# A ternary feed-forward on two float16 parts instead of three bfloat16 ones, a padded router-bias product, and a new order of work on every engine

### Which function is being tuned?

```python
def _L2_ffn_ref(x, w1, w3, w2):          # HIDDEN = 682, D_MODEL = 256
    def ternary_quant(w):
        s = jnp.mean(jnp.abs(w))
        q = jnp.clip(jnp.round(w / s), -1.0, 1.0) * s
        return w + jax.lax.stop_gradient(q - w)
    w1q, w3q, w2q = ternary_quant(w1), ternary_quant(w3), ternary_quant(w2)
    h1 = jnp.einsum('bsd,hd->bsh', x, w1q)
    h3 = jnp.einsum('bsd,hd->bsh', x, w3q)
    g = jax.nn.silu(h1) * h3
    return jnp.einsum('bsh,dh->bsd', g, w2q)

# layer 1: the down-projection biases, weighted by the routing probabilities
eo = jnp.einsum('enj,ejh->enh', g, Wdown) + bdown[:, None, :]
out = jnp.einsum('ne,enh->nh', probs, eo)
```

### What was edited?

- The ternary stage keeps signs, x and g in float16, and x and g in two parts: a float16 rounding, and the float16 rounding of what is left. One VectorE operation makes the second part where three made the second and third. TensorE has 48 products of 128 columns and 12 of 256 for each block.
- The inner size is padded from 682 to 768 with zero weights, so all six tiles are 128 wide, and the two pairs of operations on 128 and 42 partitions in the second half of the gate become one each.
- g is scaled by -0.25/s1 instead of -s3, and the output by -4 s1 s2 s3 (in the program's order of scales) instead of -s2. This takes three more operations on single columns, once.
- The router-bias product uses 128 rows, 120 of them zero, instead of 8. Two buffers are cleared once, and the array handed in is larger by 120 rows.
- In stage 3 TensorE waits before the ranking product of a block until VectorE has finished the positions of the block before.
- The order strings of all five engines are new.

```diff
 ORDER = {
     "T": (
...
-        "YWXWXWXUSSSSTRXWXYXWSSXYTYSSXVXUTTYVXWXVYUXWXUXWYVXXVXXWYYWXWYXXXXYXXXXW61Y6YXY6XY06Y62062626110-1-1-321321032132415"
...
+        "WYWXWXUSSSSRWTXXYYXVXWSSSSTZTUXXVTXWYYVXUYXWXUXVYWXXVXYWXXYWXXYWXXYXWXXX16YY6X6X0Y6260YY62616012-1--1321313022132412"
...
-        bdn = sb("bdn", [8, 256])
+        bdn = sb("bdn", [128, 256])
...
-        u3.pT = [carve(128)[0:8] for _ in range(2)]
+        u3.pT = [carve(128) for _ in range(2)]
...
-        w5.sign = carve(2132).bitcast(BF16)
-        w5.w1 = w5.sign[:, 0:1364].rearrange("p (k n) -> p k n", k=2)
-        w5.w3 = w5.sign[:, 1364:2728].rearrange("p (k n) -> p k n", k=2)
-        w5.w2 = w5.sign[:, 2728:4264].rearrange("p (k n) -> p k n", k=6)
+        w5.w1 = carve(768, F16).rearrange("p (k n) -> p k n", k=2)
+        w5.w3 = carve(768, F16).rearrange("p (k n) -> p k n", k=2)
+        w5.w2 = carve(768, F16).rearrange("p (k n) -> p k n", k=6)
...
-        u5.xs = [carve(384).bitcast(BF16).rearrange("p (q k n) -> p q k n", q=3, k=2) for _ in range(2)]
-        u5.gs = [carve(1152).bitcast(BF16).rearrange("p (q k n) -> p q k n", q=3, k=6) for _ in range(2)]
+        u5.xs = [carve(256, F16).rearrange("p (q k n) -> p q k n", q=2, k=2) for _ in range(2)]
+        u5.gs = [carve(768, F16).rearrange("p (q k n) -> p q k n", q=2, k=6) for _ in range(2)]
...
                     t.wait_ge(S["m_mk"], b + 1)
+                    if b > 0:
+                        t.wait_ge(S["m_pos"], b)
                     p = room(3, "rk", b)
...
                             mt = 4 * c + m_
-                            M = 42 if mt == 5 else 128
                             for k in range(2):
-                                for q in range(3):
-                                    m = eng.matmul(p[0:M, m_ * 128:(m_ + 1) * 128], wm[:, k, mt * 128:mt * 128 + M], u.xs[b % 2][:, q, k],
-                                                   start=(k + q == 0), stop=(k + q == 3))
+                                for q in range(2):
+                                    m = eng.matmul(p[:, m_ * 128:(m_ + 1) * 128], wm[:, k, mt * 128:(mt + 1) * 128], u.xs[b % 2][:, q, k],
+                                                   start=(k + q == 0), stop=(k + q == 2))
...
                     for k in range(6):
-                        M = 42 if k == 5 else 128
-                        for q in range(3):
-                            m = eng.matmul(p[:, 0:256], u.gs[b % 2][0:M, q, k], w.w2[0:M, k, :], start=(k + q == 0), stop=(k + q == 7))
+                        for q in range(2):
+                            m = eng.matmul(p[:, 0:256], u.gs[b % 2][:, q, k], w.w2[:, k, :], start=(k + q == 0), stop=(k + q == 6))
...
-                        eng.activation(u.a[1][:, 0:128], p[:, 0:128], ACT.Silu, scale=u.sm[:, 16:17])
-                        eng.activation(u.a[1][0:42, 128:256], p[0:42, 128:256], ACT.Silu,
-                                       scale=u.sm[0:42, 16:17]).then_inc(freed(5, "h1", b, c)[0], 1)
+                        eng.activation(u.a[1][:, 0:256], p[:, 0:256], ACT.Silu, scale=u.sm[:, 16:17]).then_inc(freed(5, "h1", b, c)[0], 1)
...
-            def split(ap, hi, mid, lo, done):
-
-                eng.tensor_tensor(ap, ap, hi, ALU.subtract).then_inc(*v.mark())
-                v.settle()
-                eng.tensor_copy(mid, ap).then_inc(*v.mark())
-                v.settle()
-                eng.tensor_tensor(lo, ap, mid, ALU.subtract).then_inc(done, 1)
...
+                    if b < 2:
+                        eng.memset(u.pT[b], 0.0).then_inc(*v.mark())
+                        v.settle()
+                    eng.tensor_copy(u.pT[b % 2][0:8], bank(3, "pT", b)[0:8, 0:128]).then_inc(freed(3, "pT", b)[0], 1)
...
-                    split(xT, xs[:, 0], xs[:, 1], xs[:, 2], S["t_xs"])
+                    eng.tensor_tensor(xs[:, 1], xT, xs[:, 0], ALU.subtract).then_inc(S["t_xs"], 1)
...
-                    split(u.g[b % 2][:, cols], gs[:, 0, cols], gs[:, 1, cols], gs[:, 2, cols], S["t_gs"])
+                    eng.tensor_tensor(gs[:, 1, cols], u.g[b % 2][:, cols], gs[:, 0, cols], ALU.subtract).then_inc(S["t_gs"], 1)
...
-                        eng.scalar_tensor_tensor(g[:, 4, :], p[:, 0:128], sm[:, 17:18], u.a[1][:, 0:128], ALU.mult, ALU.mult)
-                        eng.scalar_tensor_tensor(g[0:42, 5, :], p[0:42, 128:256], sm[0:42, 17:18], u.a[1][0:42, 128:256],
+                        eng.scalar_tensor_tensor(g[:, 4:6, :].rearrange("p k n -> p (k n)"), p[:, 0:256], sm[:, 17:18], u.a[1][:, 0:256],
                                                  ALU.mult, ALU.mult).then_inc(freed(5, "h3", b, c)[0], 1)
...
```

More of the change, by code:

```diff
@@ L75 @@
     "T": (
[L76 to L87, removed]
@@ L88 @@
-        "YWXWXWXUSSSSTRXWXYXWSSXYTYSSXVXUTTYVXWXVYUXWXUXWYVXXVXXWYYWXWYXXXXYXXXXW61Y6YXY6XY06Y62062626110-1-1-321321032132415"
-        "324154153231421534235241543251342531-41245-450332152-401533724211354253421835014315223424517384525435143224598815+43"
-        "2513417501923841528323011234+4557124385984351+424132951527130+843524851432145530129213+13212473578415248403253512435"
-        "891834+5424235597213104+53288403542114232519157321831+48534254234113257507421539881+342541241353251984+3053184715425"
@@ L92 @@
-        "4252878793234+5389843754854+8984558+9788+9+9+"),
-    "V": (
[L94 to L113, removed]
@@ L114 @@
-    "A": (
[L115 to L128, removed]
@@ L129 @@
-    "G": (
[L130 to L133, removed]
-        "wywzvxyuzvyxwzuwAxvwyztyvzuxwvuyuzxuAvwtyxuzxwyvzxvwyzuvywuxzwuvyxtzyvAzxuwuxwvyyzuvxwzutvxyzxAwyzvuwxuvwyxvuzywuxzy"
-        "vwuwxzvyAxuzvyuxwzxwvuywxzyvAzyvzuyxwzwvvwyuzvyuxzAxwyzvwuuwxvyvxuwzuyxwzvuxyuzxyvzxAwyvzwvwuuyxvzyuxzAywxzuvwvxywzu"
-        "uvwxyvuxyzxzAyzyuzwxvuvwxwwvyzvyAzyzyzA"),
+        "eababaaabeacdbdacdbaadfdgdbdgehhhhgdcigdfhhhhgdibgZdjhhhgkhgdciafdhhhhegdbigdahhhjhdkcgiafdghhhdbhgdihghehgdjcghfdkh"
@@ new lines @@
+        "hhhdgibeigdacgjhhhhdkgifdhhhhegdbagihhdghcgdhjhhhhfkdiibedgajdghhkgdcghhfdhhhheidgbgihhhhdgjcdgkhhhhfdieigdbgjdhhhhg"
+        "kcagdhhlhhfeiigdbjdghkgdhhhcgdlihhhhedfimgdbjgdhhkghhdcgifdhhhhlgdiehgdhcjgdhhkgdfhhhhdigeidgcjgdhhhhkgdfhhhhdgeiidg"
+        "hhcjgdhhkdghfidhhhgedighdjgnkhhhhgfmighhhoooigjnhhghhgkhhhhopolmiiojnppkompopqlponpooomppolqnpwpmooowpnpqwpopoooplor"
+        "pqpwoomppnwolpqrpmoowpwpnooorplpmqnolpmoolpnqmpponolooppmnpqxoopolppoqpmoppnooxpoqlppomoonppoopqloompplonopxqppmoopo"
@@ new lines @@
+        "xpnqpxooppopxoqwpposoooppsstpqpttssppststtqtxrssttxuruuvvuvvrssssuuttssttyvszusuvtCvvtsruuttAussvvBuyuzttvvsAuututsC"
+        "ssvvvutBtvyszvuuvvurtsttCsvurAsuturssyvvsztBtssAurvvuCuttusytBvvzuvvttsusAttBsyuszvvusCuCtrtAvvsytuuzuyszvtsBsvtutvv"
+        "AuuBsrsAuCtyuCvvvzvtBtssursvyuAttruCsztBvussttvvuuAssvtBvyuuttzuvvrssAtssttCsyuzvvCuuttBvvsAuusyttzuCuvvvvAsstyutzss"
+        "uCttBuuvvAvvBuBuvCvyuuzvvIABJIIJJCKIIyKJzJKIIKCJJKADBKKEEFFEGFEGFEHFEGHEFFEHGEGFFEHHEGGFEFHHEGGFHHFEGGEFHHEGGFFEHFHE"
@@ new lines @@
+        "GGEFHFEGHEFHGEGFEHHFGGEFHHEGEGFFHFHEGEGFEHHFGGFEHEHFGGFEHEHFEGGFEHEHFGGFHHEGGFHHEGGFHFHGGHIHJIIJIJKIKJIJKKKILJJMOKII"
+        "LJMLJOMKKLNKPNMPQNRSSSSTQTOPLUNRMVPQSSSSTTORLLQSSUNTMSSRTOMVPLLSSUNVQPMTSSRTOSSNSSQPOTTLMURQSSVTNSSRLTOPUNVSSPUTQSSM"
+        "TORLMVSUMLLSSSTOTQVRNUSSLTMZPSSNOQPVMTRNSQSSSPTUNOMRLTQVSSPSSZNZZOTRTUMSSSSPOQTWTWRUQSSVNSSRTONSPWXTSSSPQOXVQRTTUXWX"
+        "WYWXWXUSSSSRWTXXYYXVXWSSSSTZTUXXVTXWYYVXUYXWXUXVYWXXVXYWXXYWXXYWXXYXWXXX16YY6X6X0Y6260YY62616012-1--1321313022132412"
@@ new lines @@
+        "3541504153231241532432154354213245531-1-423045543225-14153703122143425531248351431522434125438251455743322488119725+"
+        "43354155091023841273822115343+451523485983+411423554029125371+8435280412431554375229131+1032241358142248451334755352"
+        "988113+42243545952134+5703288124241533042151597132831+84354223114245755037421538984211534+41322315598+43053748122145"
+        "52848972335+4359887438874+485545598+7988+9+9+"),
+    "V": (
+        "yhaaababbayycabacbbaacbadeeceedbbbaceebeeaaeeeeaeeceedfeebefeeecgeedeeeeffeecageedbeeaebefcfeeeedeegeefcfieeideebgee"
+        "jjeefcfeedeeibgeffeeeceeeedgeeieefcfeejdeeigeeffeeecegdeeiffeeeeceegdeeeeffeeceeeedgfeeeefeedeegeeeeffeedeeeegeejffe"
+        "edeejgeejeefeefeegklmfnfopqklpmgqnprffqipoqigprkqrrplqmpnsqrrpoqkplqrzprqmpnrqjotirrpkqlsptqrpmqnprqouupkqrpsqjprqrl"
+        "tpmjnqrrspoqipuqtprqrkplimqnrsporqiprqjjrpuqkplqmpnjqorrspkrlqmrnpkqlipmqonprqrkprqsrplqmpojqnprrqosrrkplqmpiqprqnpr"
+        "qosrrpkjqpqlpmnqrprqorsprqittjpqipqklsrmjnpqrrrpqpqokpqlspqrmrtrrnpoqpqrpqpqprurrskqpluqpmnsqpqoprrqpqprrvrtwqxpsqvv"
+        "rrrwxwvxvwxvwxwsvtutxwxIJuKvvIywJyyyAwxBxKvvIwwxxvvCJwuxwvxyyyvGyuwwADxxEvvtBKFwwxxCvvDyyyIywwExxJvvKwAGxBFvwyyyyxAv"
+        "CwwDxxIvJGKyyyyutvEIwwxBxvvJwAxCvDFBwExKwvyyyxuvGwxvAFwwxCvxvyDyyywywxvEttBFAwxxvvCutBwxGGDvwxvyyyEAwxBvCwxCwyvwxFxv"
+        "DvEyyywDtFAEBGGxvywCxyyuwxAyFvyBvDwxuwExvvGwCxvwxvwwFxDyyyyuEABvxFvwxvwxCyAyyyDwxvvEwwBGxxvvwCGDxFvwxvyyyywAxEBwCGDx"
```

(54 more changed lines are left out.)

12 lines of the change are left out of this document (9 added, 3 removed).

### Where does the old version spend its time?

The page is one execution under the profiler, slowest core; times in us unless marked ns, Lnnn a source line. Parts: engine busy times, 40 slices in busy tenths (PEclk is TensorE's granted clock), DMA queues, the critical chain, the costliest instruction groups (busy, mean ns, idle before and its releaser), DMA issues.

```text
span 2071.8 us, 46041 instructions
## 1 busy us (share of the span) xinstructions
PE 1968.2 (95%) x16038; PEld 1533.0 (74%) x16038; DVE 1684.7 (81%) x4558; ACT 1276.6 (62%) x3230; POOL 779.6 (38%) x1160
## 2 busy tenths in 40 slices
...
GB/s 343 140 2 3 78 52 2 2 2 2 13 139 192 113 169 97 133 115 74 91 65 37 29 68 2 2 126 121 223 211 226 133 167 154 186 149 183 170 127 28
DMA packets 223518, 215.75 MB, mean 104 GB/s; under 512 B 25926, under 2 KB 197992, under 8 KB 222264
## 3 DMA queue, kind: packets, MB, share of 16 engines
...
...
HBM read 115.73 MB, written 96.99 MB: 103 GB/s over the span
## 4 chain that ended last, share of the span: by engine, by line
PE 50%; DVE 24%; POOL 8%; issue 7%; DMA 5%; ACT 3%; SPq 3%; DVEq 0%; POOLq 0%; ACTq 0%
PE pb L1135 3%; PE pb L1268 3%; PE pb L1158 3%; PE pb L1107 3%; PE pb L1091 3%; PE pb L1036 3%; PE pb L1009 3%; SPq L873 2%; PE pb L1216 2%; PE pb L1143 2%; PE pb L1150 2%; PE pb L1207 2%; PE pb L1277 2%; PE pb L1100 1%; DMA turn3k<-areaA 1%
## 5 line engine op out<-in xcount | busy, mean ns | idle before, releaser
L2462 POOL TENSOR_SCALAR sm<-sm 128x1 f32<-128x1 f32 x128 | 33.5, 262 | 457.9 <-DVE sm L1752 457.3
L1517 ACT ACTIVATE areaB<-i128h,workB 128x128 f16<-128x128 f16 x512 | 156.3, 392 | 0.9 <-DVE workB L1997 0.6
L1544 ACT ACTIVATE workA<-workA 128x128 f32<-128x128 f32 x256 | 99.5, 390 | 64.0 <-DVE workA L2044 63.8
L1680 ACT ACTIVATE workA<-pb,workA 128x128 f32<-128x128 f32 x256 | 113.8, 457 | 34.5 <-DVE workA L2343 33.0
L1325 PE MATMUL pb<-areaA,workA 128*128 128x256 f32 x512 | 121.7, 382 | 3.8 <-ACT workA L1671 3.7
L1091 PE MATMUL pb<-areaB 128*128 128x128 f32 x1024 | 124.7, 277 | 0.3 <-ACT workB L1507 0.3
L1135 PE MATMUL pb<-xT,areaA 128*128 128x128 f32 x1024 | 124.7, 276 | 0.0
L1135 PEld LDWEIGHTS pb<-xT,areaA 128*128 128x128 f32 x1024 | 119.6, 192 | 5.4 <-issue 5.3
L1469 ACT ACTIVATE areaA<-pb 128x512 f32<-128x512 f32 x192 | 104.9, 603 | 28.7 <-PE pb L1009 28.2
L1325 PEld LDWEIGHTS pb<-areaA,workA 128*128 128x128 f32 x512 | 95.0, 190 | 36.5 <-issue 13.6
L1158 PE MATMUL pb<-areaA,workA 128*128 128x256 f32 x512 | 120.4, 382 | 0.5 <-DVE x L1767 0.5
...
...
## 6 DMA issues: line engine op xcount, KB each, us to landing
...
workA<-turn SPq DMA_DIRECT2D x256, 64.0 KB, 2.0
...
workB<-turn3q SPq DMA_DIRECT2D x256, 64.0 KB, 2.2
...
workA<-turn3k SPq DMA_DIRECT2D x256, 64.0 KB, 2.2
...
```

The lines of the kernel that those rows point to most:

```text
L1517: m = eng.activation(u.far[:, g], i128h[:, :], ACT.Square, bias=u.at[b % 2][:, 8 * c + g:8 * c + g + 1])
L1544: m = eng.activation(u.P[i][:, h], u.P[i][:, h], ACT.Exp, accum_out=u.den[i][:, h:h + 1], bias=u.nm[i][:, h:h + 1])
L1680: m = eng.activation(u.P[i][:, h], p[:, h * 128:(h + 1) * 128], ACT.Exp, accum_out=u.den[i][:, h:h + 1], bias=u.nb[i][:, h:h + 1], scale=u ...
```

### What were the times without the change?

| | kernel before |
|---|---|
| median of 3 runs (lowest to highest) | 2076.62 us (2071.22 to 2077.8) |
| span of the profiled execution | 2071.8 us, 46041 instructions |
| PE (TensorE matmul) busy | 1968.2 us, 95%, 16038 instructions |
| PEld (TensorE weight load, overlaps PE) busy | 1533.0 us, 74% |
| DVE (VectorE) busy | 1684.7 us, 81% |
| ACT (ScalarE) busy | 1276.6 us, 62% |
| POOL (GpSimd) busy | 779.6 us, 38% |
| chain that ended last | PE 50%, DVE 24%, POOL 8%, issue 7%, DMA 5%, ACT 3%, SPq 3% |

### Did it help?

New time over old: 0.9746, so faster.

The changed kernel takes 2021.63 us (median of 4 runs, 2019.64 to 2026.97) against 2076.05 us for the kernel before on the same chip. The ratio is 0.9746, with a 95% interval of 0.9728 to 0.9764: 54.4 us faster, where 32.5 were forecast.

The account below looks back on a forecast made before the run. The prediction took TensorE to bound the ternary stretch. Removing a third of the products gives 24.6 + 11.9 = 36.5 us, less 4 us for neighbours' gaps, so 32.5 us and 2044 us, range 2024 to 2060 us.

Parts of the forecast that it names:

- That the ternary products are bound by TensorE and that two-byte parts of either type cost the same: Ternary products, 1296 to 1432 us: TensorE busy throughout and the limit; float16 products cost what bfloat16 ones do.
- VectorE did not become the limit: Ternary stretch: VectorE loses 32.7 us, leaving at most 82 us, below TensorE's 99.5, so it doesn't become the limit.
- A third fewer products, 36.5 us: Ternary stage: 384 fewer products at 64 ns give 24.6 us, 96 fewer at 124 ns give 11.9, all on the path.
- Padding costs nothing: Ternary stage: the tile of 42 becomes 128 wide at the same number of streamed columns, so padding costs nothing.
- 4 us taken off for gaps of the neighbours: Behind the ternary stage, 1432 to 1600 us: TensorE already idles 15.2 us; shorter work can't bring transfers fully forward; 4 us lost.
- only as a risk: Whole kernel: new order could grow TensorE's 103.6 us idle time by 45 us, giving about 2089 us; chance of slower 0.03.

### Why the gain was larger than predicted

**The main cause of the gain** is TensorE work in a stretch where TensorE was the limit: with the parts and the padding in the old order the kernel took 2036.30 us against 2078.01, which is 41.7 us (95%: 37 to 46 us by the ratio). The new order brought another 16.2 us by itself (2061.79 us with the old parts). The whole change took 54.4 us off (2076.05 to 2021.63 us). Of the 21.9 us by which this exceeds the forecast, most is the new order, which the prediction counted as nothing: without it the kernel would have been at 2036.30 us, 7.7 us from the predicted 2044 and inside the forecast range.

**That the ternary products are bound by TensorE and that two-byte parts of either type cost the same** was right. Products of 128 columns follow each other every 55.8 ns as bfloat16 and as float16, those of 256 columns every 109 ns. The Trainium skill, TensorE: Matmul & The Clock Gate, Step-by-step: what each phase is for, states 55.6 ns from one product of 128 columns to the next; the trace agrees. VectorE did not become the limit, as forecast: it is busy for 75.1 of 101 us in the stretch of the kernel after, where at most 82 were expected (the rows shown summed to 32.7 us of removed work, and 39.5 went, as they left out a group). TensorE was no longer busy throughout: it is idle for about 4 us there.

**A third fewer products, 36.5 us** was the right mechanism at too large a size. With two parts alone, the tile of 42 kept, the kernel gained 25.1 us (2048.28 against 2073.33; by the ratio 19 to 31 us), and the ternary stretch shrank by 30.2 us. The prediction took 64 and 124 ns as the cost of a product. These are busy times divided by counts, and they also hold the changes of shape (neighbouring products with different numbers of active rows or columns) and, at the end of each batch, about 0.17 us in which the last product counts as busy though its follower runs. The products that go away cost 55.8 and 109.2 ns, 31.9 us in all, 4.6 less than the 36.5 of the sum.

**"Padding costs nothing"** was the step that failed in the ternary stage: padding is a gain. With the padding alone, all products kept, the kernel went from 2073.33 to 2066.58 us (0.22 to 0.48% faster, 5 to 10 us). A product whose active rows or columns differ from those of its neighbour costs TensorE 93 to 96 ns more: a 128-column product starts its successor after 149 to 152 ns instead of 56, a 256-column one after 205 instead of 109. The tile of 42 and the 8-row bias product caused 127 such changes, 12.2 us of TensorE time by this estimate, which is more than the run gained. Part of the rest is seen in the trace: with three parts still to make, VectorE became late in places, and TensorE, never idle in that stretch before, was idle for 2.96 us. What the padding is worth with two parts is less sure: with both in the old order the gain was 41.7 us, 9.8 more than the two separate gains (25.1 and 6.8), while the profiled spans add up (27.1 and 10.9 against 37.0). The profile counts the time of a change of shape as busy, since the ends of matmuls are modelled; it shows only in the distance from one start to the next. The Trainium skill, TensorEngine Tiling (Array Packing), Key Properties, says that changing the tiling mode drains TensorE. That a product on fewer rows or columns is such a change is an inference, not shown apart; it fits all changes seen here but one kind, those around the 8-column transposes, 32 in number, which cost no more than 2 ns.

**4 us taken off for gaps of the neighbours**, because shorter work cannot bring the transfers forward: a loss of about this size is there, but inside the ternary stretch and not behind it. With parts and padding in the old order TensorE was idle for 4.9 us in the stretch, where it had not been idle before; the longest wait, 2.1 us, was for a load of layer 3's weights, and in the kernel after that wait is 3.6 us. The part behind the stretch took 635.8 us instead of 640.0, so it was not held up.

**The new order counted as nothing** was the largest miss, 16.2 us. It entered the prediction only as a risk. Two things in it are seen in the traces. It puts steps of the same shape side by side in the first stage: 284 changes of shape become 230, and over the whole kernel it removes 63, 6 us by the estimate of 96 ns. And it fits the wide heads of layer 3 better: that stretch shrinks from 586.0 to 571.7 us, TensorE's idle time in it from 29.1 to 18.7 us, and its wait for one ScalarE step from 9.4 to 2.8 us. With the new order and the old parts that stretch takes 570.0 us, 16.0 less, and the first ternary product starts only 1.2 us earlier, so most of what reaches the end arises there. The gains ahead of it don't reach the end whole. The first part of the order brought the expert tiles forward by 10.7 us, but a kernel with that part alone ended only 3.3 us sooner (2033.01 against 2036.30 us). In the kernel after, the stretch from the last first-step product of the expert tiles to the first ternary product (the small heads of layer 2) takes 220.6 us instead of 208.7, and the time there at half clock (1.2 instead of 2.4 GHz) is 27.2 us instead of 13.6. With the new order and the old parts it takes 219.1 us, so the loss goes with the order. In the kernel after, TensorE stood idle for 5.0 us from 1201.05 us, and the granted clock fell at 1204.4 us, for 10.2 us; there the idle time came first. For the rest of the half clock, what between the order and the clock is cause and what is consequence stays open.

**The arithmetic of the whole**: 31.9 us of products and 190 changes of shape at 96 ns, 18.2 us, are 50.1 us, against 50.2 us between the two profiled spans and 54.4 us between the medians. That the first match is so close is luck, as waits moved both ways: TensorE idled 10.4 us less in the wide heads of layer 3, it idled about 4 us in the ternary stretch where it had not before, and the small heads of layer 2 took 12 us longer.

**That the early zero fills slowed the start** was a later theory, and it fell for five of the eight fills. With these five moved behind the first loads of the next stages, and only the DMA queue's order changed, the first gate product started at 210.7 us instead of 211.7 with the granted clock still at 0.60, and the kernel took 2089.41 us against 2078.01, the whole loss ahead of the first ternary product. The start of the kernel after is 10.6 us faster to the first gate product (in all three kernels with the new start that product begins at 200.8 to 202.4 us, in the others at 208.7 to 211.7). By exclusion this comes from the order of the compute engines; their order without the new queue order was not run. 5.2 us of it are, by the estimate, the 54 changes of shape; the time at half clock before 60 us also fell, from 17.1 to 10.2 us.
